# A graph network: negated mean and variance plus epsilon as reductions on VectorE

## The diff under test

The two small instructions that end a norm's statistics become reductions. The negated mean is a sum over the single mean, negated on output. The variance and epsilon become a sum over two neighbouring elements: the array `mv` has a third column, filled with epsilon once at the start. The number of instructions per norm and their order stay.

```diff
-        mv = {n: sb(f"mv_{n}", [P, T, 2]) for n in norm_names}
+        mv = {n: sb(f"mv_{n}", [P, T, 3]) for n in norm_names}
...
             dve.wait_ge(S["zeros_ready"], 2 + per_tile)
+            for n in norm_names:
+                dve.memset(mv[n][:, :, 2:3], EPS).then_inc(S["eps_ready"], 1)
+            dve.wait_ge(S["eps_ready"], len(norm_names))
             dve.wait_ge(S["rows_in"], 32)
...
                 for t in range(T):
-                    a = dve.bn_aggr(mv[name][:, t], st[name][:, t])
+                    a = dve.bn_aggr(mv[name][:, t, 0:2], st[name][:, t])
                 a.then_inc(mean_done[name], 1)
                 if name in ("u", "out") and count > 1:
                     dve.wait_ge(nb_ready[name], count - 1)
                 dve.wait_ge(mean_done[name], count)
-                dve.tensor_scalar(nmean[name][:], mv[name][:, :, 0], -1.0, None, ALU.mult)
-                dve.tensor_scalar(ve[name][:], mv[name][:, :, 1], EPS, None, ALU.add).then_inc(var_ready[name], 1)
+                dve.tensor_reduce(nmean[name][:], mv[name][:, :, 0:1], AX.X, ALU.add, negate=True)
+                dve.tensor_reduce(ve[name][:], mv[name][:, :, 1:3], AX.X, ALU.add).then_inc(var_ready[name], 1)
```

More of the change, by code:

```diff
@@ L219, in graph_net_kernel @@
         names = """table_ready col_rows_in rows_in more_rows_in beta_in gain_in gw_in
-            adj_a_in adj_t_in ident_ready consts_ready zeros_ready cols_turned cols_ready eyes_ready hb_ready
+            adj_a_in adj_t_in ident_ready consts_ready zeros_ready eps_ready cols_turned cols_ready eyes_ready hb_ready
             split_hi split_lo mask_edges mask_ready
```

## The program it belongs to

```python
def layernorm(x, gamma, beta):
    mu = jnp.mean(x, axis=-1, keepdims=True)
    var = jnp.var(x, axis=-1, keepdims=True)
    return (x - mu) * jax.lax.rsqrt(var + EPS) * gamma + beta
...
for l in range(attn_w.shape[0]):          # 3 layers
    si = x @ attn_w[l, :d]
    sj = x @ attn_w[l, d:]
    scores = si[:, :, None] + sj[:, None, :] + attn_b[l]
    scores = jnp.where(scores >= 0, scores, 0.2 * scores)
    scores = jnp.where(mask, scores, -jnp.inf)
    attn = jax.nn.softmax(scores, axis=-1)
    agg = jnp.einsum('bij,bjd->bid', attn, x)
    h = layernorm(x + agg, g1[l], beta1[l])                        # norm "mix"
    ff = jax.nn.gelu(h @ W1[l] + b1[l], approximate=False) @ W2[l] + b2[l]
    x = layernorm(h + ff, g2[l], beta2[l])                         # norm "mlp"
...
x = _layernorm(x + _L0_gnn_ref(...), axis=-1)                      # norm "u"
x = _layernorm(x + _L1_gnn_ref(x, L1_gnn_W, L1_gnn_a, adj), axis=-1)   # norm "out"
```

## Baseline

| what | value |
| --- | --- |
| time, median of 3 runs | 1398.96 us (1396.89 to 1400.22) |
| the profiled execution's own time | 1401.27 us |
| its span | 1399.5 us |
| TensorE (PE) busy | 1341.9 us, 96% |
| VectorE (DVE) busy | 1102.3 us, 79% |
| ScalarE (ACT) busy | 1042.6 us, 75% |
| GpSimd (POOL) busy | 667.1 us, 48% |
| TensorE busy from 300 to 600 us | 299.02 of 300 us |
| TensorE busy from 1340 to 1400 us | 33.61 of 60 us |

### Profiler output for the unedited kernel

One profiled execution on the slowest core, in us unless ns is written; L12 is line 12 of the kernel. 1 busy time (PEld: TensorE's weight loads), 2 busy tenths in 40 slices (PEclk: granted clock), 3 DMA queues, 4 the chain that ended last, 5 costly groups with the idle time before them and its releaser, 6 DMA issues. The chain is left out here.

```text
span 1399.5 us, 26354 instructions
## 1 busy us (share of the span) xinstructions
PE 1341.9 (96%) x9173; PEld 1163.4 (83%) x9173; DVE 1102.3 (79%) x3453; ACT 1042.6 (75%) x1703; POOL 667.1 (48%) x566
## 2 busy tenths in 40 slices
PE   2999999999999999999999999999999999999965
PEld 1888888888888888888888888888888888888854
DVE  6888777787796886878878696887979788696785
ACT  3788787787687787867788687787767787787744
POOL 2443434445454354455545454365555436455541
PEclk9999999999999999999999999999999999999988
DMA  8210000021001000111210001011210000002011
GB/s 274 80 46 9 9 16 27 9 84 46 24 13 31 9 27 16 46 43 42 61 31 28 9 12 32 8 46 49 70 50 12 24 16 28 8 13 69 1 39 65
DMA packets 61873, 53.22 MB, mean 38 GB/s; under 512 B 19720, under 2 KB 59948, under 8 KB 61740
## 3 DMA queue, kind: packets, MB, share of 16 engines
q1 hardware_dynamic: 61740, 51.54, 12.8%
HBM read 30.56 MB, written 8.39 MB: 28 GB/s over the span
## 5 line engine op out<-in xcount | busy, mean ns | idle before, releaser
L623 ACT ACTIVATE gh<-hid,cols 128x512 fp32r<-128x512 f32 x384 | 265.6, 692 | 265.2 <-PE hid L896 261.9
L904 PE MATMUL ff<-w2h,gh 128*128 128x256 f32 x1536 | 443.3, 289 | 6.4 <-DVE gl L1302 6.3
L908 PE MATMUL ff<-w2h,gl 128*128 128x256 f32 x1536 | 434.7, 283 | 0.0
L906 PE MATMUL ff<-w2l,gh 128*128 128x256 f32 x1536 | 432.9, 282 | 0.0
L894 PE MATMUL hid<-hth,w1h 128*128 128x512 f32 x768 | 316.5, 412 | 4.9 <-DVE htl L1529 4.0
L904 PEld LDWEIGHTS ff<-w2h,gh 128*128 128x128 f32 x1536 | 290.2, 189 | 26.4 <-DVE gl L1302 16.5
L896 PE MATMUL hid<-hth,w1l 128*128 128x512 f32 x768 | 303.4, 395 | 0.0
L895 PE MATMUL hid<-htl,w1h 128*128 128x512 f32 x768 | 303.1, 395 | 0.0
L906 PEld LDWEIGHTS ff<-w2l,gh 128*128 128x128 f32 x1536 | 290.5, 189 | 6.4
L908 PEld LDWEIGHTS ff<-w2h,gl 128*128 128x128 f32 x1536 | 289.8, 189 | 0.0
L1302 DVE TENSOR_TENSOR gl<-hid,gh 128x512 fp32r<-128x512 f32 x336 | 228.1, 685 | 73.0 <-ACT hid L624 71.6
(11 more groups left out here) (117 smaller groups left out, 2211.9 us busy)
## 6 DMA issues: line engine op xcount, KB each, us to landing
xs<-xb SPq DMA_DIRECT2D x96, 128.0 KB, 2.4
u<-in_x_dram SPq DMA_DIRECT2D x16, 512.0 KB, 4.9
xb<-in_x_dram SPq DMA_DIRECT2D x15, 512.0 KB, 3.8
out_dram<-u SPq DMA_DIRECT2D x12, 512.0 KB, 3.2
u<-in_L_gnn_W_dram SPq DMA_DIRECT2D x3, 1024.0 KB, 7.3
wh<-in_L_gnn_W_dram SPq DMA_DIRECT2D x3, 1024.0 KB, 7.3
adj_a<-in_adj_dram SPq DMA_DIRECT2D x16, 128.0 KB, 4.1
adj_t<-in_adj_dram SPq DMA_DIRECT2D x16, 128.0 KB, 2.2
```

The lines of the kernel that those rows point to most:

```text
L623: act.activation(gh[:, m % 4], hid[:, m % 2], ACT.Gelu, bias=cols[:, c:c + 1])
L904: pe.matmul(ff[:, t], gh[:, m % 4, n], w2h[:, l, m], start=(m == 0 and t % 2 == 0), stop=False, skip_group_check=True)
L906: pe.matmul(ff[:, t], gh[:, m % 4, n], w2l[:, l, m], start=False, stop=False, skip_group_check=True)
L908: a = pe.matmul(ff[:, t], gl[:, m % 4, n], w2h[:, l, m], start=False, stop=(m == M - 1), skip_group_check=True)
```

## Timing with the edit

Run time stayed within half a per cent, down by 0.4%.

| | before | after |
| --- | --- | --- |
| median of 8 runs on the same chip | 1399.87 us | 1394.43 us |
| lowest to highest | 1396.89 to 1402.54 | 1392.35 to 1395.77 |
| the profiled execution's own time, its span | 1401.27, 1399.5 | 1395.77, 1394.0 |
| TensorE busy | 1341.9 | 1339.4 |
| VectorE busy | 1102.3 | 1089.2 |

The change is faster: the ratio after to before is 0.996, with a 95% interval of 0.9948 to 0.9973. By the medians that is 5.4 us, or 0.4%.

A forecast was written before the change was run, and what follows sets the result against it. TensorE was taken to bound the kernel, busy for 96% of the span. Of some 10 us of its idle time that VectorE ends, 2 us were taken as gained, giving 1397.0 us, between 1391.5 and 1401.0.

The forecast's parts named there:

- The case called likeliest: Whole kernel: a time within 0.2% of before, chance 0.53; faster by over 0.2% had 0.37, slower 0.10.
- something on GpSimd held the scalings: In the four norms' small VectorE instructions: most likely GpSimd's long additions and products on the same memory delay them, 21.0 us.
- a small reduction costs what an undisturbed scaling does: On VectorE: a reduction over four or eight elements costs about the old instruction's undisturbed time, 171 ns in norm u.
- The way to a slower kernel: Reductions cost 100 ns more for each of 256, VectorE loses 26 us, a fifth reaches TensorE: 1404 us; slower 0.10.
- VectorE gets back nearly 21 us: On VectorE: the old instructions' excess over their undisturbed time, summed over mlp, mix, out and u's variance, is nearly all recovered.
- The four terms of that sum: Excess in mlp, mix, out and u's variance: 48 x 142 + 48 x 103 + 16 x 318 + 16 x 264 ns.
- part would come back: On VectorE: some excess returns as the next instruction with two inputs from memory waits for GpSimd instead; no size given.
- TensorE gains 2 us: At TensorE's waits on gl and htl that VectorE ends: 2 us of about 10 us taken as gained.
- some 10 us of TensorE's waits: TensorE idle time that VectorE ends: 6.3 us on gl before the second product, 4.0 us on htl before the first.

## Review

### Why the prediction was right, and where its size fell short

**Direction and time.** 1397.0 us was predicted, between 1391.5 and 1401.0; 1394.43 was measured, against 1399.87 before (ratio 0.996, 0.9948 to 0.9973). The direction and the range held, the range because it was wide: the gain is 0.4%, 5.4 us where about 2 were forecast. The case called likeliest, no change beyond 0.2%, did not come.

**The main cause.** The old scalings waited for GpSimd. 40 of 256 were long in the trace of before, by 21.3 us in all, and each ended 22 to 29 ns after a GpSimd operation on two tensors; of 256 reductions none was over 161 ns, though 77 began with more than 100 ns of such an operation to go. What counted most were two of the 40: in the norm u, twice, a scaling of 4 elements a partition took 2.35 us, VectorE had no slack to make it up, and TensorE waited 1.94 and 1.93 us for the last low part of the slot. With the reductions these waits are 1.12 and 0.83 us, 1.9 us less. With the reductions in the norm u alone, 32 of the 256 instructions, the kernel took 1396.54 us against 1400.06 (ratio 0.9964); with them in the norm out alone it gained nothing clear of noise (0.9999, 0.9989 to 1.0009), nor with the new array layout and the old scalings (0.9995, 0.9983 to 1.0007).

**That something on GpSimd held the scalings, and would not hold a reduction: right.** With only the negated mean reduced, the long instances moved to the scaling behind it (means of 301, 254 and 431 ns for mlp, mix and u, against 157 for the reductions before them), TensorE's two waits for the low part stayed at 1.91 us, and the time was 1399.15 against 1400.24 (ratio 0.999, 0.9978 to 1.0001).

**That a small reduction costs what an undisturbed scaling does: right.** 157 and 151 ns, against 170 and 161. The way to a slower kernel, 100 ns more for each, did not come.

**That VectorE gets back nearly 21 us: too much.** (The four terms of that sum add to 21.1, not 21.0.) The two lines took 24.1 us less, but VectorE was busy for only 13.1 us less. The prediction said that part would come back, as later instructions wait for GpSimd in place of the scalings, and gave no size. The mechanism was right: up to 11.0 us came back, 3.8 of them in the product with the gain row, where 12 of 48 instances now take over 1500 ns (1 before), and 4.1 in the masks of the second attention, all of these long ones begun while GpSimd had an operation on two tensors to finish.

**That TensorE gains 2 us: the step that was mis-sized.** The forecast took 2 of some 10 us of TensorE's waits, without a working. The 10 us were two of the rows that VectorE ends, 6.3 us for the low part of the second product and 4.0 us for that of the first; the trace of before has 5.2 us more that VectorE ends (3.9 on the masks, 0.8 and 0.5). That 2 us came near the 1.9 us gained on the two waits for the low part is luck. It left out a second path, from VectorE over GpSimd's power and ScalarE's norm to the transposes of the MLP's next input, whose waits name ScalarE and not VectorE. There TensorE's weight loads waited 5.0 us in 12 places before and 3.1 after, 1.9 us less; with the reductions in the norms mix and mlp alone the wait fell just so, and the kernel took 1398.28 against 1400.24 (ratio 0.9983, 0.9970 to 0.9996).

**What stays open.** Both paths make 3.8 of the 5.4 us, which is the lower end of the gain by its interval (3.8 to 7.3 us). The other 1.6 us are not shown. They seem to lie in the norm u: with the reductions there alone the gain was at least 3.1 us by its interval, while TensorE's wait for the low part fell by 2.0 us (6.3 to 4.3). One candidate is TensorE's granted clock. In the trace of before it stood at its lower level, 1.2 GHz, from 650.5 to 653.9 us, 1.5 us after the start of the product that had waited 1.94 us, and only 16 matrix products fall in that stretch, where 27 did at 2.4 GHz in the trace of the kernel with the new array layout and the old scalings. But that trace had the same wait and no such stretch, and so had the others that kept it. The mean granted clocks of whole runs point to the clock as well: with the reductions in the norm u alone, 5 of 12 runs had a mean of 0.994, with a median of 1395.66 us; of 23 runs of the kernel before on that chip one had it, and 13 stood at 0.992, with a median of 1399.92. No run tells the clock and the waits apart.

### What to carry to other kernels

Where tiny instructions of VectorE have a mean well above their shortest time, as here 489 against 169 ns, suspect that some of them wait: look up what GpSimd does when the long ones end, and try a form that does not wait, here a reduction over one or two elements in place of a scaling. The gain is not the sum of the delays: 21 us of them were worth 5 us, and the larger part of that came with the norm u, where two instances stood in slots in which VectorE had no slack. When the gain is sized, follow a late result over every engine that it passes; a wait of TensorE that names ScalarE can begin in VectorE.

### What the runs showed of the hardware

A reduction on VectorE over 4 or 8 elements a partition took 157 and 151 ns, no more than a scaling of 4 elements (170 and 161), and ran at that speed beside GpSimd's operations on two tensors (none of 256 over 161 ns). The low-part subtraction, with one input in PSUM, was also never held: its 336 instances lie between 673 and 693 ns, though 149 of them began with more than 100 ns of such an operation to go, while instructions with both inputs in SBUF were (the product with the gain row 1210 to 2821 ns). The Trainium skill, page "SBUF — State Buffer", section "Who interferes with whom", says that an instruction of VectorE with two SBUF inputs contends with a GpSimd instruction that reads SBUF; these rows agree.

The time of one and the same kernel went with its mean granted clock: of 35 runs of the kernel before on one chip, 14 had a mean of at most 0.990 and a median of 1403.7 us, and 19 had at least 0.992 and a median of 1399.5. A difference of half a per cent takes many runs for this reason.
